# Decoder kernel: loads split by first use, three ring banks in the 64-wide attention, and the output bias of the last cross attention added by GpSimd

## What was changed

The load block issues the first two tiles of x, the identity and the first weights ahead of the rest, and nobody waits in it any more; each user waits for what it reads. l0a and l1a have three ring banks and one bank for the value products. In l3x TensorE makes one row set of the bias at the start, ScalarE copies it to SBUF, GpSimd adds it to each batch's x in place after that x has been turned, and the bias matmul of the output product is gone. ScalarE copies the turned x ahead of the Ln and Exp. VectorE's add is written at the head of group 2 instead of at the end of group 1, which is the same place among its instructions.

```diff
@@ -110,16 +110,17 @@
 def load_stage(core, first):
 
     nc = core.nc
-    loaded = core.ctx.enter_context(nc.semaphore("load_done"))
+    loaded = {n: core.ctx.enter_context(nc.semaphore(f"{n}_loaded")) for n in ("first", "rest", "ctx_t")}
+    core.loaded = loaded
     with nc.Block() as block:
         @block.sync
         def _(sp):
-            sp.dma_start(core.x[:, :, :], core.dram["x_tiles"]).then_inc(loaded, 16)
-            sp.dma_start(core.ident[:, :], core.dram["ident"]).then_inc(loaded, 16)
-            sp.dma_start(core.causal[:, :, :], core.dram["causal"]).then_inc(loaded, 16)
-            sp.dma_start(core.ctx_t[:, :, :], core.dram["ctx_t"]).then_inc(loaded, 16)
+            sp.dma_start(core.x[:, 0:QT, :], core.dram["x_tiles"][:, 0:QT, :]).then_inc(loaded["first"], 16)
+            sp.dma_start(core.ident[:, :], core.dram["ident"]).then_inc(loaded["first"], 16)
             prefetch(core, sp, first, 0)
-            sp.wait_ge(loaded, 64)
+            sp.dma_start(core.causal[:, :, :], core.dram["causal"]).then_inc(loaded["rest"], 16)
+            sp.dma_start(core.x[:, QT:NT, :], core.dram["x_tiles"][:, QT:NT, :]).then_inc(loaded["rest"], 16)
+            sp.dma_start(core.ctx_t[:, :, :], core.dram["ctx_t"]).then_inc(loaded["ctx_t"], 16)
 
         @block.gpsimd
         def _(pool):
@@ -973,7 +974,7 @@
     NK = a.kv_heads // 2
     WIDTH = P + S
     KEYS, S_AT = (P, S), (0, P)
-    LAG_T, LAG_PV = 2, 3
+    LAG_T, LAG_PV, RINGS = 2, 3, 3
     tasks, BOTH = a.tasks, ("act", "dve")
     with ExitStack() as ctx:
         st = Stage(core, name, ctx)
@@ -993,10 +994,10 @@
         ot = [sb(f"ot{i}", [P, PAIRS, S]) for i in range(2)]
         stats, mv, rstd = sb("stats", [P, NT, 6]), sb("mv", [P, NT, 2]), sb("rstd", [P, NT])
 
-        ring = [ps(f"ring{i}", [P, 2, S]) for i in range(2)]
+        ring = [ps(f"ring{i}", [P, 2, S]) for i in range(RINGS)]
         ps_s = [ps(f"ps_s{j}", [P, 2 * S]) for j in range(2)]
         ps_t = [ps(f"ps_t{j}", [P, 2 * S]) for j in range(2)]
-        ps_o = [ps(f"ps_o{i}", [P, 2, S]) for i in range(2)]
+        ps_o = ps("ps_o", [P, 2, S])
 
         brought, ring_done = sem("brought"), sem("ring_done")
         taken = {e: sem(f"{e}_taken") for e in ("act", "dve")}
@@ -1005,7 +1006,7 @@
         stats_ready, rstd_ready, min_begun = sem("stats_ready"), sem("rstd_ready"), sem("min_begun")
 
         def bank(n):
-            return ring[tasks.names.index(n) % 2]
+            return ring[tasks.names.index(n) % RINGS]
 
         def batches(eng, batch):
 
@@ -1051,6 +1052,7 @@
             if after:
                 prefetch(core, sp, after, len(core.stages))
             clear_previous(core, sp)
+            sp.wait_ge(core.loaded["ctx_t"], 16)
 
         @block.gpsimd
         def _(pool):
@@ -1061,6 +1063,7 @@
                 pool.tensor_copy(xb[:, :, :], core.x[:, bass.ds(b * QT, QT), :])
                 pool.drain().then_inc(brought, 1)
 
+            pool.wait_ge(core.loaded["rest"], 32)
             for b in range(1, 4):
                 bring(b, b == 1)
             with pool.Fori(4, B) as b:
@@ -1074,12 +1077,12 @@
 
                 if isinstance(b, int) and b < 0:
                     at = tasks.names.index(n)
-                    same = [m for m in tasks.names[:at] if m[0] != "y" and (tasks.names.index(m) - at) % 2 == 0]
+                    same = [m for m in tasks.names[:at] if m[0] != "y" and (tasks.names.index(m) - at) % RINGS == 0]
                     if same:
                         pe.wait_ge(taken["act"], tasks.after_task(b, same[-1], ("act",)))
                     return
                 at = tasks.names.index(n)
-                same = [m for i, m in enumerate(tasks.names[:at]) if (i - at) % 2 == 0 and (before if m[0] == "y" else after)]
+                same = [m for i, m in enumerate(tasks.names[:at]) if (i - at) % RINGS == 0 and (before if m[0] == "y" else after)]
                 if same:
                     eng = "dve" if same[-1][0] == "y" else "act"
                     pe.wait_ge(taken[eng], tasks.after_task(b, same[-1], (eng,)))
@@ -1157,12 +1160,12 @@
                     pe.wait_ge(taken["act"], tasks.before(b, ("act",)))
                 pe.wait_ge(pt_act, g + 1)
                 pe.wait_ge(pt_dve, g + 1)
-                wait_past(pe, o_taken, g - 1)
+                wait_past(pe, o_taken, g)
                 for j in range(2):
                     head = 2 * (n // REP) + j
                     for k in range(QT):
                         low, at = (0, 0) if k == 0 else (P, S)
-                        mm = pe.matmul(ps_o[n % 2][j * D:(j + 1) * D, 0, low:S], v[pp][:, k, head, :],
+                        mm = pe.matmul(ps_o[j * D:(j + 1) * D, 0, low:S], v[pp][:, k, head, :],
                                        pt[n % 2][:, j, at:at + S - low], start=k == 0, stop=k == QT - 1)
                 mm.then_inc(pv_done, 1)
 
@@ -1190,8 +1193,10 @@
                     for n in due(b, t, before, after):
                         run_task(b, par, n, before, after)
 
-            pe.wait_ge(w_loaded, w_n)
+            pe.wait_ge(core.loaded["first"], 32)
             for n in due(-1, 0, False, True):
+                if n == tasks.names[1]:
+                    pe.wait_ge(w_loaded, w_n)
                 run_task(-1, 1, n, False, True)
             batches(pe, batch)
 
@@ -1253,7 +1258,7 @@
                     return
                 g, n, pp = found
                 act.wait_ge(pv_done, g + 1)
-                act.activation(ot[pp][:, n, :], ps_o[n % 2][:, 0, :], ACT.Copy).then_inc(o_taken, 1)
+                act.activation(ot[pp][:, n, :], ps_o[:, 0, :], ACT.Copy).then_inc(o_taken, 1)
 
             def batch(b, par, before, after):
                 for t in range(PAIRS):
@@ -1338,7 +1343,7 @@
                     for n in due(b, t, before, False):
                         add(b, int(n[1]))
 
-            dve.wait_ge(w_loaded, w_n)
+            dve.wait_ge(core.loaded["rest"], 32)
             batches(dve, batch)
             aggregate(dve, stats, mv, stats_ready, range(NT - QT, NT))
             normalise_tiles(dve, core, mv, rstd, rstd_ready, 2, range(NT - QT, NT))
@@ -2604,12 +2609,13 @@
         low, total = sb("low", [P, WIDE]), sb("total", [P, WIDE])
         high_part, low_part = ([sb(f"{n}{i}", [P, WIDE], BF16) for i in range(2)] for n in ("high_part", "low_part"))
         unif, share = ([sb(f"{n}{i}", [P, WIDE]) for i in range(2)] for n in ("unif", "share"))
-        ot = sb("ot", [P, FC, S])
+        ot, bias_row = sb("ot", [P, FC, S]), st.spare(1, 1, DM)[:, 0]
         stats, mv, rstd = sb("stats", [P, NT, 6]), sb("mv", [P, NT, 2]), sb("rstd", [P, NT])
         ring, ps_o = ps("ring", [P, 2, S]), ps("ps_o", [P, FC, S])
         pairs = [ps(f"pair{i}", [P, 2, WIDE]) for i in range(3)]
 
         mask_loaded, mask_used, mask_made = sem("mask_loaded"), sem("mask_used"), sem("mask_made")
+        bias_done, bias_ready, x_biased = sem("bias_done"), sem("bias_ready"), sem("x_biased")
         consts_ready, zeros_ready = sem("consts_ready"), sem("zeros_ready")
         x_brought, k_brought, v_brought = sem("x_brought"), sem("k_brought"), sem("v_brought")
         done = {n: sem(f"{n}_done") for n in ("xt", "kq", "v", "y")}
@@ -2666,6 +2672,11 @@
                 pool.tensor_copy(xb[:, :, :], core.x[:, bass.ds(n * QT, QT), :])
                 pool.drain().then_inc(x_brought, 1)
 
+            def add_bias(n):
+                x = core.x[:, bass.ds(n * QT, QT), :]
+                pool.tensor_tensor(x, x, bias_row[:, :, :].to_broadcast([P, QT, DM]), ALU.add)
+                pool.drain().then_inc(x_biased, 1)
+
             def bring_k(n):
                 pool.tensor_copy(ct[:, :, :], core.ctx_t[:, :, bass.ds(n * S, S)])
                 pool.drain().then_inc(k_brought, 1)
@@ -2678,6 +2689,7 @@
                 if of_batch(m, -2):
                     pool.wait_ge(done["xt"], m + 2)
                     bring_x(m + 2)
+                    add_bias(m + 2)
                 if of_batch(m, 1):
                     pool.wait_ge(mask_loaded, m * 16)
                     wait_past(pool, pv_done, (m - 3) * GROUPS + 3)
@@ -2703,6 +2715,10 @@
             pool.sem_inc(mask_used, 1)
             bring_x(1)
             bring_k(1)
+            pool.wait_ge(bias_ready, 1)
+            pool.wait_ge(done["xt"], 1)
+            add_bias(0)
+            add_bias(1)
             turns(pool, turn, 1)
             rstd_on_pool(core, pool, mv, rstd, stats_ready, rstd_ready, 1, NT - QT)
             rstd_on_pool(core, pool, mv, rstd, stats_ready, rstd_ready, 2, QT, NT - QT)
@@ -2778,8 +2794,7 @@
                 pe.wait_ge(o_taken, 2 * (m - 2))
                 for i in range(QT):
                     for c in range(FC):
-                        pe.matmul(ring[:, i, :], ot[:, c, i * P:(i + 1) * P], wo[:, c, :], start=c == 0, stop=False)
-                    mm = pe.matmul(ring[:, i, :], core.ones_row[:, 0:P], bo, start=False, stop=True)
```

(15 more changed lines are left out.)

## What the kernel has to compute

```python
x = _layernorm(x + _L0_attn_ref(x, L0_attn_Wq, L0_attn_Wk, L0_attn_Wv, L0_attn_Wo), axis=-1)
...
x = _layernorm(x + _L1_attn_ref(x, L1_attn_w_kv_down, L1_attn_w_kv_up, L1_attn_w_q, L1_attn_w_out), axis=-1)
...
def _L3_xattn_ref(query, key, value, mask, Wq, bq, Wk, bk, Wv, bv, Wo, bo):
    ...
    Q = _split_heads(query @ Wq + bq, B)
    K = _split_heads(key @ Wk + bk, B)
    V = _split_heads(value @ Wv + bv, B)
    energy = jnp.einsum('bhqd,bhkd->bhqk', Q, K) / scale
    energy = jnp.where(mask == 0, jnp.asarray(NEG_INF, energy.dtype), energy)
    attention = jax.nn.softmax(energy, axis=1)
    x = jnp.einsum('bhqk,bhkd->bhqd', attention, V)
    x = x.transpose(0, 2, 1, 3).reshape(B, -1, D_MODEL)
    return x @ Wo + bo
```

## Where the time went without the edit

| what | value |
|---|---|
| time, median of 3 runs | 3430.99 us (3428.94 to 3438.53) |
| profiled execution | 3438.46 us, span 3436.7 us |
| TensorE (PE) matmul busy | 2788.8 us, 81% |
| VectorE (DVE) busy | 1815.3 us, 53% |
| ScalarE (ACT) busy | 1329.4 us, 39% |
| GpSimd (POOL) busy | 297.9 us, 9% |
| l0a, about 22 to 340 us | PE 304.99 of 318 us busy, clock 0.99 |
| l1a, about 944 to 1326 us | PE 348.22 of 382 us busy, clock 0.99 |
| most of l3x, 3000 to 3330 us | PE 274.04 and DVE 244.35 of 330 us busy, clock 0.90 |

### Profiler output for the unedited kernel

How to read it: one execution, slowest core, us unless ns; L and a number is a source line. 1 busy time by engine, 2 the same in 40 slices (tenths; PEclk the granted TensorE clock), 3 DMA queues, 4 the chain that set the end, 5 groups by cost and what they waited for, 6 DMA issues and landing times. The chain is left out here.

```text
span 3436.7 us, 60320 instructions
## 1 busy us (share of the span) xinstructions
PE 2788.8 (81%) x21084; PEld 2000.1 (58%) x21176; DVE 1815.3 (53%) x5841; ACT 1329.4 (39%) x3034; POOL 297.9 (9%) x328
## 2 busy tenths in 40 slices
PE   6999898696689998984877878982899789788865
PEld 4776565596566665652555655651677566545532
DVE  2556455302345555557886774555223356567764
ACT  4776443121256654542112534540222133344432
POOL 0000210000000001000001001113000120111010
PEclk9999999555799999996888989995999999889985
DMA  2000200122200000001001000000000000000000
GB/s 96 1 0 1 70 19 0 74 98 98 89 18 1 0 0 28 1 0 39 0 0 43 1 1 9 0 13 21 28 27 26 1 14 0 7 10 7 6 1 25
DMA packets 25963, 75.00 MB, mean 22 GB/s; under 512 B 11067, under 2 KB 12354, under 8 KB 21062
## 3 DMA queue, kind: packets, MB, share of 16 engines
q1 hardware_dynamic: 25798, 72.89, 5.9%
HBM read 70.78 MB, written 2.10 MB: 21 GB/s over the span
## 5 line engine op out<-in xcount | busy, mean ns | idle before, releaser
L2550 DVE SCALAR_TENSOR_TENSOR x_res<-l2f_ps_y,l2f_by_e,x_res 128x256 f32<-128x256 f32 x128 | 56.0, 479 | 235.4 <-PE l2f_ps_y L2406 235.4
L1293 DVE CUSTOM_DVE_ANT_0 l1a_s_sb<-l1a_ps_s,causal 128x128 f32<-128x128 f32 (+1 forms) x256 | 76.0, 353 | 134.9 <-PE l1a_ps_s L1147 134.8
L819 DVE CUSTOM_DVE_ANT_0 l0x_masked<-l0x_pair,l0x_table 128x256 f32<-128x256 f32 x256 | 90.8, 420 | 61.5 <-PE l0x_pair L539 60.9
L819 DVE CUSTOM_DVE_ANT_0 l1x_masked<-l1x_pair,l1x_table 128x256 f32<-128x256 f32 x256 | 90.7, 420 | 59.3 <-PE l1x_pair L539 58.9
L1283 DVE TENSOR_TENSOR l0a_s_sb<-l0a_s_sb,causal 128x512 f32<-128x512 f32 x64 | 44.8, 699 | 136.9 <-ACT l0a_s_sb L1224 136.9
L1238 ACT ACTIVATE l1a_p_sb<-l1a_s_sb,l1a_row_min 128x128 f32<-128x128 f32 (+1 forms) x256 | 112.5, 443 | 0.2
L2920 ACT ACTIVATE l3x_e<-l3x_pair 128x1024 f32<-128x1024 f32 x64 | 62.5, 1021 | 118.9 <-PE l3x_pair L2821 118.9
L2406 PE MATMUL l2f_ps_y<-l2f_out_part,l2f_put 128*128 128x256 bf16 x768 | 89.7, 280 | 7.2 <-POOLq L2332 4.9
L823 DVE TENSOR_REDUCE l2x_peak<-l2x_pair 128x4 f32<-128x1024 f32 x64 | 75.4, 1221 | 37.4 <-PE l2x_pair L539 36.1
L2371 PE MATMUL l2f_ps_x<-l2f_pick,l2f_x_part 128*128 128x256 bf16 x768 | 88.1, 278 | 8.0 <-DVEq L2543 8.0
L2791 PE MATMUL l3x_pair<-l3x_qz,l3x_kz 32*128 32x256 f32 x1024 | 81.1, 427 | 15.8 <-DVE arena L2958 7.1
(11 more groups left out here) (746 smaller groups left out, 7037.1 us busy)
## 6 DMA issues: line engine op xcount, KB each, us to landing
l0f_w<-in_l0f_w_first SPq DMA_DIRECT2D x16, 1024.0 KB, 6.6
l0f_w<-in_l0f_w_second SPq DMA_DIRECT2D x8, 1024.0 KB, 5.9
l2f_wd<-in_l2f_wd SPq DMA_DIRECT2D x8, 768.0 KB
arena<-in_l0f_w_slot SPq DMA_DIRECT2D x2, 2048.0 KB, 7.8
arena<-in_l2f_wu SPq DMA_DIRECT2D x4, 682.0 KB
arena<-in_l2a_rpb SPq DMA_DIRECT2D x1, 2144.0 KB
l2a_rpb_t<-in_l2a_rpb_t SPq DMA_DIRECT2D x1, 2144.0 KB, 9.2
x_res<-in_x_tiles SPq DMA_DIRECT2D x1, 2048.0 KB, 7.5
```

Of the source, the lines that this page charges most:

```text
L819: last = dve.tensor_tensor_reduce(masked[:, 2 * half + j, cols], src[:, j, cols], tab, 1.0, -3e38, ALU.add, ALU.max, peak[t % 2][:, i, at: ...
L1293: last = dve.tensor_tensor_reduce(s_sb[t % 2][:, j, cols], ps_s[j][:, cols], core.causal[:, i, 0:KEYS[i]], 1.0, 3e38, ALU.add, ALU.min, ro ...
```

## A guess before measuring

The prediction took TensorE to set the pace in two of three changed stretches. Launch 11.5, l1a 21, l0a 1 and l3x 11 sum to 44.5 us off 3431, giving 3387 us, range 3370 to 3405 us.

## On the chip

Change in run time: -1.5%.

The changed kernel takes 3379.4 us (median of 4, 3375.01 to 3385.36) against 3430.6 us of the kernel before timed with it: a ratio of 0.9847 with a 95% interval of 0.9826 to 0.9869, so about 51 us less. The forecast was 3387 us.

A forecast was written before the change was run, and what follows sets the result against it.

The forecast's parts named there:

- The launch: Kernel start: loading the first x tiles, identity and weights (2.85 MB) first takes 11.5 us off.
- the reckoning by the bytes ahead of it: Launch: load time in proportion to bytes, 20.5 x 2.85 / 6.8 = 8.6 us after the first issue at 0.8.
- a fixed part: Launch: allowance on top of the load time in proportion to bytes, giving 10 to 12 us.
- l0a: Stage l0a: hardly waits for its ring; 1 us counted as gain from three banks.
- l1a: Stage l1a: third ring bank removes 21 of 24.5 us of TensorE's waits for ScalarE to empty a bank.
- l3x: Stage l3x: moving the bias off TensorE and copying x earlier take 11 us off in all.
- the bias matmul: l3x output product: its bias matmul is about 1.2 us in each of 8 batches, 10 us of TensorE work.
- ScalarE's order: l3x: ScalarE's earlier copy of x takes away up to 6.9 us of waits.
- GpSimd's slowing of VectorE: l3x: GpSimd's eight extra adds may slow VectorE; no separate size given, set against the gains to reach 11 us.
- waits that change hands: l3x: two engines trade waits; no separate size given, set against the gains to reach 11 us.
- a threat to l1a: l1a: granted clock 0.84 instead of 0.99 would add about 62 us, time near 3449 us; chance of slower 0.02.

## Looking back

### Why the prediction came out near the time, and where it did not

The forecast was 3387 us, 44.5 us under the kernel before; the measured time is 3379.4 us, 51 us under. The main cause is the third ring bank in l1a: 29.1 of the 60 us between the two profiles, and with two ring banks put back alone l1a took 385.7 us again against 355.9 us, with both old waits (15.4 and 9.1 us). The second is l3x with 18.8 us, the third the launch with 8.8 us up to the start of l0x.

The launch (forecast 11.5 us). TensorE's first projections wait for the last weight; they were at 23.1 us and are at 12.9 us, 10.2 us earlier, and 10.3 to 12.2 us earlier in the six other profiles with this launch. The size was right to about 1 us. But the reckoning by the bytes ahead of it, 2.85 of 6.8 MB, gave 9.4 us after the start by itself; what brought it near was a fixed part that had no row behind it.

l0a (forecast 1 us gained by the third bank). Wrong in sign: counted from its first projection the stage took 323.3 and 323.6 us in two profiles with two ring banks, and 324.9 to 326.1 us in six with three, so it lost 1 to 3 us. One place is seen. At the start, q1 used to take the bank that q0 had left; with three banks it takes that of v0, the task just ahead of it, and stands 0.69 us idle until ScalarE has copied it. A rotation over more banks is no gain where tasks are skipped, as here the y tasks of a first batch.

l1a (forecast 21 us, measured 29.1 us). The mechanism was right, the term too small. TensorE's waits for ScalarE to empty a ring bank came to 24.5 us of idle time, and 21 us of it were counted. But in the period that was read each wait cost 1.24 us from start to start where 1.08 us were shown as idle, and three tasks in eight batches make 24 such, 29.8 us. TensorE had no other wait to fall into: with 343 of 356 us busy it gave back nothing. The forecast discounted for that without a row behind it. One bank instead of two for the value products cost nothing, as the stage came back to its old time with two ring banks and that single bank.

l3x (forecast 11 us: 10 us by the bias matmul, up to 6.9 us by ScalarE's order, less GpSimd's slowing of VectorE). The gain came, 18.8 us, but not from where it was put, so that the sum came near is in part luck. With the bias back on TensorE and GpSimd's add left out the stage took 340.3 us, not longer than the 343.6 us of the changed kernel. With the old order of ScalarE alone it took 356.3 us. So the order brings about 13 us with the bias on GpSimd, and 22 us or more with it on TensorE (362.4 and 373.9 us against 340.3 us); by the medians of whole kernels it is 11 us (1 to 20 us) and 22 us (12 to 31 us). The bias move in itself is worth nothing that could be measured: the whole kernel's ratio is 0.9847 with it and 0.9834 without, with intervals of about 0.002 to each side. Its two halves are both there. The matmul alone is worth 12.6 us of the stage (340.3 us with it and 327.7 us without it, neither with GpSimd's add, both at a clock of 0.94), near the forecast's 10 us. GpSimd's add alone costs 15.9 us of it (343.6 us against 327.7 us), where the forecast had taken off some 6 us for it and for waits that change hands. These two sizes are of one profile each; the ratios of the whole kernels, 0.9834, 0.9827 and 0.9847, lie too close to show either.

The step that failed is that work and waits were summed at a fixed clock. The forecast spoke of the granted clock only as a threat to l1a, where it stayed at 0.99. In l3x it decides. Half of the time at the lower level is lost to a TensorE that is busy then: in the changed kernel its matmuls of 512 columns start every 0.43 us at 3086.5 to 3087.4 us and every 0.21 us from 3087.6 us on. Taking that half off each profile leaves two groups, apart by the bias matmul:

| l3x of which kernel | time | clock | at the lower level | time less half of it |
|---|---|---|---|---|
| before | 362.4 us | 0.89 | 80 us | 322 us |
| changed, but l3x as before | 373.9 us | 0.86 | 105 us | 322 us |
| changed, but bias on TensorE | 340.3 us | 0.94 | 41 us | 320 us |
| changed | 343.6 us | 0.90 | 69 us | 309 us |
| changed, but two ring banks (same l3x) | 341.7 us | 0.91 | 62 us | 311 us |
| changed, but old order | 356.3 us | 0.87 | 93 us | 310 us |
| changed, no bias at all | 327.7 us | 0.94 | 39 us | 308 us |
| changed, wait filled | 333.2 us | 0.95 | 33 us | 317 us |

The bias matmul is worth 11 to 12 us there, as eight output products that fell from 3.18 to 1.82 us ask for (10.9 us). ScalarE's order is worth 1 to 2 us there, less than its waits; the rest of its 13 us and more is clock. And GpSimd's add costs 1 to 3 us there, but raises the time at the lower level from about 40 to 62 and 69 us, 11 to 15 us lost; so it gives back what the matmul's removal won. The filled kernel stands higher because its 2.42 us of zero products in a batch do not all fit into waits. The last column is a reckoning with a clock read to 0.01, good to about 2 us, and supposes that TensorE sets the pace throughout; but the two steps that it separates were also run. Without the add, the stage was 16 us shorter. With TensorE's wait filled with products of zeros, and the add kept, it was 10.4 us shorter, although it had more to do. Both are readings of one profile each; on the whole kernel they are 7 and 8 us, which the intervals do not tell from nothing.

The chain within a batch is this. GpSimd's add of 2.01 us stands beside two products of VectorE and stretches them from 2.97 us to 3.63 us (2.36 us where GpSimd does nothing). TensorE waits 2.98 us for them instead of 2.32 us. After that wait the changed kernel's TensorE ran some 10 us at 1.2 GHz, from 3077 to 3087 us of the span; without the add it was back after about 4 us, and with the wait filled it did not fall. This happens in three of the eight batches, as the other five adds do not meet these products: the three waits are 0.66 us longer each, 2 us in all, and the lower level behind them lasts 10, 10 and 3 us. In one batch of the kernel before, the copy of x behind Ln and Exp put another wait of 0.90 us right behind the 2.32 us.

The Trainium skill says in "TensorE: Matmul & The Clock Gate", Part 1, that the gate follows how busy TensorE has been of late and that activity is what releases it; the filled wait agrees, 0.95 granted against 0.90. In "GPSIMD Engine Reference", section 1, Specifications, it says that GpSimd and VectorE share their SBUF interfaces and that VectorE instructions with two SBUF inputs contend there; the two products read both inputs from SBUF, and the 3.63 us against 2.36 us agree, as do the adds themselves: 2.01 us beside these products, and 1.27 us at 2972.4 us beside a VectorE instruction that takes one of its inputs from PSUM.

What stays open: the whole kernel gained 15 us (6 to 25 us) by the third bank, where the stages say about 28 us; stages with unchanged code differ by up to 4 us from profile to profile. Which batches fall to the lower level in l3x was not controlled beyond the one wait that was filled, and that GpSimd's add costs the whole kernel what it costs the stage is not shown.

### What to carry to other kernels

A wait for a PSUM bank behind ScalarE is removed whole by one more bank if TensorE has no other wait near; count it from start to start, not by the idle time shown, and look whether a bank that is used in turn a period later can be given up for it. Where a stage's granted clock is under 1, price a wait of TensorE by the stretch at the lower level that follows it, not by its own length: here three waits that were 0.66 us longer each, 2 us in all, went with a stage 16 us longer in the profiles. Before work goes from TensorE to GpSimd, see which VectorE instructions run beside it and who waits for them.

### What the runs showed of the hardware

- Five matmuls of zeros in each batch, put into an idle stretch of TensorE, raised its granted clock in the stage from 0.90 to 0.95 and shortened the stage from 343.6 to 333.2 us.
- GpSimd's add of 128x512 float32 took 1.27 us, and 2.01 us beside VectorE products with both inputs in SBUF; VectorE's add of the same size, one input in PSUM, took 0.69 us. Two VectorE products of 128x1024 with both inputs in SBUF took 2.36 us alone, 2.97 us beside a copy and a tensor_scalar of GpSimd, and 3.63 us with the add between those.
- The first 2.85 MB of the launch had landed at 10.9 to 12.9 us after the start of the span, in seven profiles, where 6.8 MB had at 21.3 us.
